# A fused attention and mixture-of-experts block: the routing-weight and down-bias matmuls go from 64 contracted rows to 128

### Which function is being tuned?

```python
logits = x @ Wr + br
aff = sigmoid(logits)
top_v, top_i = top_k(aff, 8)
w_full[t, top_i] = top_v / (sum(top_v) + 1e-09)
shared = (silu(x @ Wg_s + bg_s) * (x @ Wu_s + bu_s)) @ Wd_s + bd_s
gate = silu(einsum('th,ehi->eti', x, Wg) + bg)
up = einsum('th,ehi->eti', x, Wu) + bu
down = einsum('eti,eih->eth', gate * up, Wd) + bd
routed = einsum('te,eth->th', w_full, down)
x = x + gb * (shared + routed)
```

### What does the change do?

`weightT` gets 128 rows. The weights are written four times side by side (`weight4`), so that after the transpose rows 0 to 31 and 64 to 127 hold high parts and rows 32 to 63 low parts. The lower half of `pick` is filled with zeros once. `bd_h` and `bd_l` become one operand `bd_hhl` with rows high, high, low, zero, and the two bias matmuls of a tile become one.

```diff
-        bd2 = sb("bd2", [2 * EXPERTS, P])
-        bd_h = sb("bd_h", [2 * EXPERTS, P], F32R)
-        bd_l = sb("bd_l", [2 * EXPERTS, P], F32R)
+        bd3 = sb("bd3", [P, P])
+        bd_hhl = sb("bd_hhl", [P, P], F32R)
...
-        weight2 = sb("weight2", [P, BLOCKS, 2 * EXPERTS])
+        weight4 = sb("weight4", [P, BLOCKS, P])
...
-        weightT = v_hl[0:2 * EXPERTS, 0, :].rearrange("p (r t) -> p r t", r=2)
+        weightT = v_hl[:, 0, :].rearrange("p (r t) -> p r t", r=2)
-        pick = qT_hl[0:2 * EXPERTS, :, :].rearrange("p a (u n) -> p (a u) n", n=P)
+        pick = qT_hl[:, :, :].rearrange("p a (u n) -> p (a u) n", n=P)
...
-            sp.dma_start(bd2[0:EXPERTS, :], bd).then_inc(ffn_in, 16)
-            sp.dma_start(bd2[EXPERTS:, :], bd).then_inc(ffn_in, 16)
+            for c in range(3):
+                sp.dma_start(bd3[c * EXPERTS:(c + 1) * EXPERTS, :], bd).then_inc(ffn_in, 16)
...
+            dve.memset(bd3[:], 0.0)
...
-                    last = dve.tensor_scalar(weight2[:, k, :].rearrange("p (c e) -> p c e", c=2),
-                                             chosen[:, k:k + 1, :].broadcast_to([P, 2, EXPERTS]),
+                    last = dve.tensor_scalar(weight4[:, k, :].rearrange("p (c e) -> p c e", c=4),
+                                             chosen[:, k:k + 1, :].broadcast_to([P, 4, EXPERTS]),
...
-                    dve.memset(f32(bd_l[:]), 0.0)
-                    dve.tensor_copy(bd_h[:], bd2[:]).then_inc(bd_high, 1)
+                    dve.memset(f32(pick[2 * EXPERTS:, :, :]), 0.0)
+                    dve.tensor_copy(bd_hhl[:], bd3[:]).then_inc(bd_high, 1)
                     dve.wait_ge(bd_high, 1)
-                    dve.tensor_tensor(bd_l[0:EXPERTS, :], bd2[0:EXPERTS, :], f32(bd_h[0:EXPERTS, :]), ALU.subtract)\
-                        .then_inc(bd_split, 1)
+                    dve.tensor_tensor(bd_hhl[2 * EXPERTS:3 * EXPERTS, :], bd3[2 * EXPERTS:3 * EXPERTS, :],
+                                      f32(bd_hhl[2 * EXPERTS:3 * EXPERTS, :]), ALU.subtract).then_inc(bd_split, 1)
...
-                act.activation(weightT[:, r, :], bank[0:2 * EXPERTS, :], ACT.Copy).then_inc(weight_high, 1)
+                act.activation(weightT[:, r, :], bank[:, :], ACT.Copy).then_inc(weight_high, 1)
...
-                    mm = pe.transpose(bank[0:2 * EXPERTS, P * k:P * (k + 1)], weight2[:, 4 * u + k, :], eye[:])
+                    mm = pe.transpose(bank[:, P * k:P * (k + 1)], weight4[:, 4 * u + k, :], eye[:])
...
-                    pe.matmul(acc_ps[:], bd_h[:], weightT[:, q, :], start=True, stop=False)
-                    pe.matmul(acc_ps[:], bd_l[:], weightT[:, q, :], start=False, stop=False)
+                    pe.matmul(acc_ps[:], bd_hhl[:], weightT[:, q, :], start=True, stop=False)
```

More of the change, by code:

```diff
@@ L383, in bass_adaln_attention_moe @@
         ATTN_IN = 16 * 7
-        FFN_IN = 16 * 15
+        FFN_IN = 16 * 16
         @block.gpsimd
@@ L519, in _ @@
             for k in range(2):
-                pool.tensor_scalar(pick[:, k * HEADS:(k + 1) * HEADS, :], pick_raw[k], 1.0, 1.0, ALU.mult, ALU.mult)\
-                    .then_inc(pick_done, 1)
+                pool.tensor_scalar(pick[0:2 * EXPERTS, k * HEADS:(k + 1) * HEADS, :], pick_raw[k], 1.0, 1.0,
+                                   ALU.mult, ALU.mult).then_inc(pick_done, 1)
             tile_body(0, 0, True)
@@ L801, in split_weight @@
                 dve.wait_ge(weight_high, t + 1)
-                dve.tensor_tensor(weightT[EXPERTS:, r, :], bank[EXPERTS:2 * EXPERTS, :],
-                                  f32(weightT[EXPERTS:, r, :]), ALU.subtract).then_inc(weight_split, 1)
+                dve.tensor_tensor(weightT[EXPERTS:2 * EXPERTS, r, :], bank[EXPERTS:2 * EXPERTS, :],
+                                  f32(weightT[EXPERTS:2 * EXPERTS, r, :]), ALU.subtract).then_inc(weight_split, 1)
             def prepare_tile(step):
```

### What did one profiled run look like?

The page is one execution under the profiler, slowest core; times in us unless marked ns, Lnnn a source line. Parts: engine busy times, 40 slices in busy tenths (PEclk is TensorE's granted clock), DMA queues, the critical chain, the costliest instruction groups (busy, mean ns, idle before and its releaser), DMA issues.

```text
span 1156.5 us, 21038 instructions
## 1 busy us (share of the span) xinstructions
PE 1114.5 (96%) x5820; PEld 846.1 (73%) x5820; DVE 810.6 (70%) x1799; ACT 649.0 (56%) x1328; POOL 539.9 (47%) x606
## 2 busy tenths in 40 slices
PE   4999999999999999999999999989999999999998
PEld 3777777787887778778777878756666666666665
DVE  5777777777777677777677777767666576566554
ACT  2566665566665466666456666545555454454443
POOL 4444543544443444443444444246445455454444
PEclk9999999999999999999999999989999999999999
DMA  8000000000000000000000000000000000000000
GB/s 265 2 0 0 0 0 1 1 0 0 0 0 0 0 0 0 0 0 0 0 1 0 0 0 17 3 1 1 10 1 9 10 0 9 0 10 10 1 10 9
DMA packets 12693, 10.73 MB, mean 9 GB/s; under 512 B 2032, under 2 KB 11760, under 8 KB 12272
## 3 DMA queue, kind: packets, MB, share of 16 engines
q1 hardware_dynamic: 12656, 10.28, 2.9%
HBM read 8.18 MB, written 2.10 MB: 9 GB/s over the span
## 4 chain that ended last, share of the span: by engine, by line
PE 83%; DVE 8%; issue 4%; ACT 2%; POOL 1%; DMA 1%; SPq 0%; ACTq 0%; POOLq 0%; DVEq 0%
PE mixed L330 22%; PE scores L330 12%; PE turned L1166 10%; PE turned L330 9%; PE scores L1155 6%; PE scores L1152 6%; PE scores L1156 5%; PE scores L1313 5%; PE project L330 5%; DVE nmax L564 3%; PE scores L1154 1%; ACT probs L939 1%; DVE pT_hl L582 1%; DMA qT<-in_L_attn_Wo_dram 1%; DVE yT L661 1%
## 5 line engine op out<-in xcount | busy, mean ns | idle before, releaser
L330 PE MATMUL mixed<-pT_hl,v_hl 128*128 128x512 f32 (+3 forms) x1152 | 288.4, 367 | 0.9 <-DVE pT_hl L582 0.8
L947 ACT ACTIVATE pT_hl<-turned 128x512 fp32r<-128x512 f32 (+3 forms) x384 | 187.5, 490 | 167.6 <-PE turned L1166 167.6
L494 POOL TENSOR_TENSOR pT_hl<-probs,pT_hl 128x512 fp32r<-128x512 f32 x136 | 175.3, 1289 | 192.3 <-ACT pT_hl L1043 192.3
L423 POOL TENSOR_SCALAR probs<-probs,rtotal 128x512 f32<-128x512 f32 (+6 forms) x224 | 165.5, 743 | 186.1 <-DVE rtotal L569 186.1
L582 DVE TENSOR_TENSOR pT_hl<-turned,pT_hl 128x512 fp32r<-128x512 f32 (+3 forms) x384 | 209.1, 551 | 46.5 <-ACT pT_hl L947 40.7
L564 DVE TENSOR_REDUCE nmax<-scores 128x1 f32<-128x512 f32 (+7 forms) x256 | 192.3, 753 | 68.6 <-PE scores L1156 68.5
L939 ACT ACTIVATE probs<-scores,nmax 128x512 f32<-128x512 f32 (+7 forms) x256 | 189.4, 740 | 81.4 <-DVE nmax L564 81.4
L1166 PE MATMUL turned<-eye,probs 128*128 128x128 f32 x1152 | 189.1, 278 | 6.2 <-DVE probs L575 2.0
L330 PEld LDWEIGHTS mixed<-pT_hl,v_hl 128*128 128x128 f32 x1152 | 178.4, 190 | 22.2 <-DVE pT_hl L582 9.1
L850 DVE SCALAR_TENSOR_TENSOR probs<-scores,b,probs 128x512 f32<-128x512 f32 x128 | 95.9, 749 | 131.2 <-PE scores L330 127.9
L1064 ACT ACTIVATE probs<-turned,b 128x512 f32<-128x512 f32 x136 | 93.5, 687 | 154.8 <-PE turned L330 152.4
(11 more groups left out here) (139 smaller groups left out, 1439.2 us busy)
## 6 DMA issues: line engine op xcount, KB each, us to landing
x<-in_L_attn_x_dram SPq DMA_DIRECT2D x4, 512.0 KB, 7.5
out_dram<-x SPq DMA_DIRECT2D x8, 256.0 KB, 2.3
w<-in_L_ffn_Wg_dram SPq DMA_DIRECT2D x1, 1024.0 KB, 6.8
w<-in_L_ffn_Wu_dram SPq DMA_DIRECT2D x1, 1024.0 KB, 7.1
w<-in_L_ffn_Wd_dram SPq DMA_DIRECT2D x1, 1024.0 KB, 8.8
wq<-in_L_attn_Wq_dram SPq DMA_DIRECT2D x1, 512.0 KB, 5.3
peT<-in_pe_dram SPq DMA_DIRECT2D x1, 512.0 KB, 5.4
qT<-in_L_attn_Wo_dram SPq DMA_DIRECT2D x1, 512.0 KB, 6.6
```

The costliest lines, as they stand in the source:

```text
L330: mm = pe.matmul(to, left[a], right[c], start=first and n == 0, stop=last and n == 2)
L423: pool.tensor_scalar(probs[:, at], probs[:, at], rtotal[:, i:i + 1], 1.0, ALU.mult, ALU.mult)\
L494: pool.tensor_tensor(act_hl[:, LO, z, :], hf[:, r, :], f32(act_hl[:, HI, z, :]), ALU.subtract)\
L947: act.activation(pT_hl[:, HI, s % RING, at], turned[s % 2][:, at], ACT.Copy).then_inc(p_high, 1)
```

### What were the times without the change?

| | |
|---|---|
| time, median of 3 runs | 1157.84 us |
| profiled execution, span | 1156.5 us |
| TensorE matmul busy | 1114.5 us (96%) |
| VectorE / ScalarE / GpSimd busy | 810.6 / 649.0 / 539.9 us |
| share of TensorE in the chain that ended last | 83% |
| expert part, from its first gate matmul to the end | 759.7 to 1156.5 us |
| pick matmuls in it (line 1313) | 128 |
| bias matmuls in it (lines 1319 and 1320) | 8 and 8 |

### What happened to the run time?

The edit saved 3.3% of the run time.

| | before | after |
|---|---|---|
| time, median of 4 runs | 1158.21 us | 1119.94 us |
| ratio to before, 95% interval | | 0.9666 (0.9652 to 0.9679) |
| profiled execution, span | 1156.5 us | 1118.5 us |
| first gate matmul of the expert part | 759.7 us | 765.9 us |
| first bias matmul of the eight | 770.9 us | 772.5 us |

The kernel became 38.3 us faster. The forecast was 1106 us with a range of 1100 to 1117, so the direction was right and the size too large by 14 us.

A forecast was written before the change was run, and what follows sets the result against it. TensorE alone was taken to set the pace in the expert part. From 1157.8 us, minus 51 (switches) and 5 (bias), plus 2 (zeroing) and 2 (new waits), the forecast was 1106 us, range 1100 to 1117.

The forecast's parts named there:

- The switch between 64 and 128 contracted rows: Expert part, TensorE: each change costs about 0.2 us; removing both from each of 128 picks saves 50 to 52 us.
- The merged bias matmul: Expert part, a tile's bias: 0.42 + 0.23 + 0.88 becomes 0.23 + 0.70, saving 0.60 us, times eight 5 us.
- VectorE should still follow: Expert part: VectorE's share rises to 65 of about 86 us; 1 to 2 us of new waits in the first tile.
- Zeroing pick's lower half: Path into the expert part: VectorE zeroes 64x2048 elements of pick, at most 2.7 us, estimated 2.
- The strongest rival: 0.2 us delays belong to pick's operands and buffers; bias gains 2, zeroing and VectorE cost 4 to 5; slower: 0.03.

### Why was the forecast right in its main mechanism and wrong in its size?

**The switch between 64 and 128 contracted rows is what TensorE paid for: right, and it is the main cause.** The forecast read from the chain that the first matmul after each change of the row count comes about 0.2 us late, 0.40 us for each of 128 picks. After the change pick takes 0.23 us instead of 0.43 and the three up matmuls 0.70 instead of 0.90. With pick alone put back on 64 rows the kernel took 1157.41 us against 1119.94 with 128, and 1157.23 of the kernel before. The buffers, the semaphores and everything else of the change stayed as they were, so it is the row count. The Trainium skill, page "TensorEngine Tiling (Array Packing)", section "Key Properties", has the rule: "Mode switching requires drain". The trace agrees and puts the price at 0.2 us in either direction for float32r matmuls of 512 columns; a second 64-row matmul behind a first one took 0.23 us and paid nothing.

**The merged bias matmul saves 0.6 us a tile, 5 us in all: right to within 1 us.** With pick back on 64 rows and the bias merged, the seven tiles between the first and the last bias matmul took 336.9 us against 340.6 before, 0.5 us a tile.

**VectorE should still follow, with 1 to 2 us of new waits: wrong, and this is the step that failed.** It was read from a busy share, 65 of about 86 us. By the prices the seven tiles between the first and the last bias matmul should have saved 49 us, and they saved 34.4: 14.6 us went to a TensorE that was held up. Of that, 9.7 us are new idle time that the trace names (11.1 against 1.4 before): six waits for VectorE's normalisation of a later tile, three for the routing weights, and two short ones. The forecast looked for new waits only in the first tile, and there they came to 1.8 us, as it allowed. The other 7.9 us lie in later tiles, for which it allowed nothing. A further 1.6 us are clock: behind the longest wait (2.57 us, in the first tile, ending at 788.6 us) TensorE's granted clock was 0.50 from 790 to 792 us, where the 1.4 us wait before the change had left it at 1.00. From the four transposes behind the wait to the end of the three groups that follow it took 3.7 us, and 2.1 at the full clock in the kernel with GpSimd's subtraction shortened. The last 3.3 us are named by no wait and stay open in their parts; matmuls that come a few tenths late behind a wait are among them.

What makes the normalisation late is mainly GpSimd, not VectorE's own work. In the kernel after, each of the six four-column TENSOR_SCALAR operations of VectorE (a tensor combined with a scalar; this one prepares the normalisation) began while a GpSimd subtraction of 1.29 us was running and ended 0.01 to 0.03 us after it: it took 0.87 to 1.03 us instead of 0.17. Two normalisations took 2.34 instead of 0.60 in the same way. Both lie in the 2.32 us period of a unit, where earlier the 2.72 us period left room to catch up. With GpSimd's subtraction cut to 64 of 512 columns and VectorE's work unchanged, the four-column operation took 0.17 us every time, the waits for the normalisation fell from 7.1 to 0.9 us, and the kernel took 1109.48 us. That experiment also ends the low parts of the hidden values earlier; TensorE had no wait for those between 770 and 1110 us, which speaks against this as the reason. GpSimd's own step of the normalisation had ended 1.5 us or more before VectorE began the first one of each tile, so that step was not late. The Trainium skill, page "SBUF — State Buffer", section "SBUF: two separate sides", describes an exclusive lock between VectorE operations that use a second port and GpSimd operations, in which the one that comes second is blocked for the whole instruction of the first. The ends that coincide agree with it, and the subtraction had begun first each time.

The waits for the routing weights (3.2 us) did not change in that experiment. In the trace VectorE works through the routing of the next batch (the eight match and replace pairs, then weighing) between the products of the current tile, without being blocked. With pick back on 64 rows and the wider weight copies kept, these waits were absent, so the wider copies alone do not make them. That the series is too long for the shorter period is what the trace suggests; no run was made on it alone.

**Zeroing pick's lower half costs 2 us: nearly right for the zeroing itself, but not for what it set off.** The memset took 1.76 us and began 0.47 us late, 2.3 us on the way into the expert part. It also made TensorE wait 2.77 us at one go, and behind that wait the granted clock was 0.50 from 742 to 744 us, which took another 1.1 us. The kernel with pick back on 64 rows had the same zeroing and the same wait, kept the full clock, and lost 2.3 us only. Without the memset the whole kernel took 1116.60 us against 1119.94. That difference of 3.3 is not the price of the zeroing: some 2.5 of it go with an early fall of the clock, told next, that the profiled execution without the memset did not have, and one run of the kernel after, with the same mean clock as that execution, was only 0.9 us slower than the median without the memset.

**Not foreseen: the clock.** In the profiled execution of the kernel after, TensorE's granted clock was 0.50 (the lower of its two levels, 1.2 GHz) from 32 to 36 us, and attention went on 2.5 us later from there. Three of its four runs had the mean clock of 0.993 of the profiled one and took 1119.9 to 1120.3 us, the fourth had 0.996 and took 1117.5. That fits with the dip in three of the four, though only one has a profile. The kernels of the experiments, which start with the same work, showed no such dip in their profiled executions, so it isn't shown to be the change's doing. The other way, the first two units of the expert part ran at the lower level in the kernel before (three gate matmuls in 1.62 us) and mostly at the higher one after (0.94 us), which gave about 3 us back.

The account of the 14 us: the seven tiles lost 14.6 us where 2 were allowed, 12.6 more. The first gate matmul came 6.2 us later than before the change where 2 were forecast, 4.2 more (2.5 the early dip, 2.3 the zeroing, 1.1 the clock behind it, 0.2 the rest of the change). Less the 3 us given back, this makes 13.8.

**The strongest rival, that the delays are pick's own and stay, giving 1161 us, fell:** they went with the row count.

### What carries over to other kernels?

Look in the chain of waits for the first matmul after a change of the contracted row count; where TensorE is the limit, padding a small contraction with copies or zeros to the neighbours' 128 rows cost nothing on TensorE here (0.23 us for the matmul either way) and saved two switches, 0.4 us, each time. When the limiting engine gets 15% faster, do not read the followers' headroom from their busy shares: list the side work that it waits for at a fixed place in the order, and see whether its short VectorE operations stand next to long GpSimd ones. One-time preparation on the way into a stage costs its length, its start, and what the pause does to TensorE's clock, here 3.4 us for a memset of 1.76. And when two medians differ by a few microseconds, look at the granted clock of the stages ahead of the change first.

### What did the runs show of the hardware?

A change between 64 and 128 contracted rows costs TensorE 0.2 us in each direction, though the 64-row matmul alone is as fast as a 128-row one (0.23 us). A VectorE TENSOR_SCALAR of four columns can take 0.9 to 1.1 us beside a GpSimd subtraction, against 0.17 alone, and ends with it; before the change, too, its median was 1.01 us over seven, and it cost nothing there.

The same wait of TensorE can end in either clock. Behind a wait of 2.8 us ahead of the expert part the granted clock fell to 0.50 in the kernel after and in the one with the short split, and stayed at 1.00 in the one with pick on 64 rows.

Earlier in the kernel after, TensorE's clock fell after a stretch in which TensorE was never idle for more than 1.4 us at a time. The kernel after, busy time of each engine in stretches of 2 us from 28 to 40 us:
```profile
core 0: us, PE busy (x) PEld busy (x) DVE busy (x) ACT busy (x) POOL busy (x), PEclk, DMA share, GB/s
28.00:30.00 2.00, 0.62 (x5) 0.36 (x4) 1.30 (x4) 1.29 (x4) 1.29 (x4) 1.00 0.00 0
30.00:32.00 2.00, 1.23 (x8) 1.11 (x8) 1.21 (x5) 0.96 (x5) 1.34 (x3) 0.72 0.00 0
32.00:34.00 2.00, 2.00 (x6) 1.26 (x6) 0.00 (x0) 0.00 (x0) 0.59 (x2) 0.50 0.03 8
34.00:36.00 2.00, 2.00 (x7) 1.44 (x6) 1.23 (x1) 0.01 (x1) 0.00 (x0) 0.50 0.00 0
```
The same stretches of the kernel before:
```profile
28.00:30.00 2.00, 0.97 (x8) 0.81 (x8) 1.14 (x5) 1.34 (x4) 1.53 (x4) 1.00 0.00 0
30.00:32.00 2.00, 1.24 (x8) 0.85 (x6) 0.96 (x4) 0.92 (x4) 1.34 (x4) 1.00 0.00 0
32.00:34.00 2.00, 2.00 (x13) 1.64 (x12) 1.12 (x1) 0.00 (x0) 0.14 (x1) 1.00 0.00 0
```
TensorE was busy 0.62 us of the first two in the one and 0.97 us in the other, and only the one fell to 0.50. With pick on 64 rows it was busy 0.69 us there and the clock stayed at 1.00. What decides between the two is not shown; it was worth 2.5 us here.
